# First eight slots of a one-core feature-interaction kernel: rows of slot 0 spread by TensorE, first tile handled in halves, layer 1 one slot ahead until slot 7

### Which function is being tuned?

```python
e = jnp.stack([tbl_0[ids[:, 0]], ..., tbl_23[ids[:, 23]]], axis=1)   # (2048, 24, 16)
Xk = X0 = e
for W in (W0, W1, W2):                                               # each to 64 rows
    Wr = W.reshape(F_, Xk.shape[1], W.shape[1])
    Xk = jnp.einsum('bfd,bhd,fho->bod', X0, Xk, Wr)
    outs.append(Xk.sum(axis=2))
h = jnp.concatenate([concat(outs), dense_ctx], axis=1)
h = jnp.maximum(h @ W_top1 + b_top1, 0.0)
h = jnp.maximum(h @ W_top2 + b_top2, 0.0)
y = h @ W_top3
```

### What does the change do?

Slot 0's `x1w` is no longer loaded by DMA: TensorE multiplies `x1` by a selection matrix `rows_of` and ScalarE copies the four parts from PSUM. Tile 0 is split in two halves of dimensions, turned with a signal after half, and copied out by ScalarE (first half) and VectorE (second half). Layer 1 of slot 1 stands behind the spread of slot 0; layer 1 of slot 2 moves into slot 1; in slots 2 to 7, layer 1 of slot q+1 (not q+2) is computed in slot q. Slot 7 computes both slot 8 and slot 9; from slot 8 on the order is as before. Tiles 2 to 5 are turned at the ends of slots 2, 4, 6 and 7. Slots 1 and up are still loaded by the eight DMAs.

```diff
+        def turned_early(q):
+            if q == 1:
+                return 1
+            return (q + 3) // 2 if q % 2 == 1 and q >= 9 and (q + 3) // 2 < TILES else None
+        def turned_late(q):
+            return {2: 2, 4: 3, 6: 4}.get(q)
+        def sums_ahead(q):
+            return q + 2 if 8 <= q and q + 2 < SLOTS else None
+        def sums_of_next(q):
+            return q + 1 if 2 <= q <= 7 else None
+        def sums_before(q):
+            return 0 if q < 0 else q + 2 if q <= 6 else min(q + 3, SLOTS)
...
-            for p in range(SLOTS):
+            for p in range(1, SLOTS):
                 load_x1w(p)
...
+            def copy_x1w(h, out):
+                act.wait_ge(x1_spread, h + 1)
+                nc.scalar.activation(x1w[:, 0, h, :], out.rearrange("p k c -> p (k c)"), copy).then_inc(x1w_spread, 1)
...
+            def spread_x1(h, out):
+                for k in range(2):
+                    m = nc.tensor.matmul(out[:, k, :], rows_of[64 * k:64 * k + 64, h, :], x1[64 * k:64 * k + 64, 0, :], start=True, stop=True)
+                m.then_inc(x1_spread, 1)
...
             def slot(q):
...
+                pe.wait_ge(x1_copied, sums_before(q - 1) if q else 2)
                 contract(q, 0)
                 contract(q, 1)
...
-                if plain:
-                    pe.wait_ge(turn_copied, p // 2 + 1)
+                if p or p1:
+                    pe.wait_ge(turn_copied, (p or p1) + 1)
                     pe.wait_ge(multiplied, products_of(n))
-                    add_pairs(p, 0, n % 2)
+                    add_pairs(p or p1, 0, here)
...
                 collect_x0t(q)
                 contract(q, 2)
                 contract(q, 3)
-                if plain:
-                    layer1(p, 0)
+                if p1:
+                    pe.wait_ge(squared, 3 * p1 + 1)
+                    add_pairs(p1, 1, here)
+                if p or p1:
+                    layer1(p or p1, 0, into)
...
                 spread_x0(n + 2)
-                if plain:
+                if p or p1:
                     pe.wait_ge(multiplied, products_of(n + 1))
-                    add_pairs(p, 1, (n + 1) % 2)
+                    add_pairs(p or p1, 1 if p else 2, other)
...
                 contract(q, 7)
-                if plain and t is not None:
-                    layer1(p, 1)
+                if p and t:
+                    layer1(p, 1, into)
+                if p1:
+                    layer1(p1, 1, into)
+                    layer1(p1, 2, into)
...
+                if q == 7:
+                    pe.wait_ge(x1_copied, 9)
+                    layer1(9, 0, into)
+                    pe.wait_ge(squared, 29)
+                    add_pairs(9, 2, here)
+                    layer1(9, 1, into)
...
-            add_pairs(0, 0, 0)
-            add_pairs(0, 1, 1)
+            pe.wait_ge(turn_helped, 1)
+            add_pairs(0, 0, ring[0])
+            add_pairs(0, 1, ring[1])
             pe.wait_ge(squared, 1)
-            add_pairs(0, 2, 0)
-            layer1(0, 0)
-            layer1(0, 1)
-            add_pairs(1, 0, 1)
-            layer1(0, 2)
...
+            for c in range(3):
+                layer1(0, c, 0)
             spread_x0(0)
+            spread_x1(0, pair)
+            spread_x1(1, ring[1])
+            pe.wait_ge(x1w_spread, 1)
+            spread_x1(2, pair)
+            pe.wait_ge(x1w_spread, 2)
+            spread_x1(3, ring[1])
+            pe.wait_ge(x1w_spread, 3)
+            add_pairs(1, 0, pair)
...
             for q in range(SLOTS):
                 slot(q)
-                if q == 0:
-                    pe.wait_ge(diag_done, 1)
-                    turn(1)
-                    pe.wait_ge(multiplied, products_of(2))
-                    sums_at_once(2, 0)
```

More of the change, by code:

```diff
@@ L140, in loads_of @@
         def loads_of(q):
[L142 to L152, removed]
+            return 32 * (q // 2 + q % 2)
+        def turned_early(q):
[10 more added lines that the diff above has]
+            return 0 if q < 0 else q + 2 if q <= 6 else min(q + 3, SLOTS)
         block = ctx.enter_context(nc.Block())
@@ L220, in split_hi, with copy_turned_rows, copy_turned @@
                 nc.scalar.activation(parts[:, :, 0:F], emb[:, t % 2].rearrange("p f d -> p d f"), copy).then_inc(hi_done, 1)
-            def copy_turned(t):
-                act.wait_ge(turned, t + 1)
+            def copy_turned_rows(t, r):
                 for odd in range(2):
                     rows = pair[64 * odd:64 * odd + TURNED].rearrange("p k (j r g b) -> p r g (k j) b", r=4, g=G, b=CB)
[L227 to L231, removed]
+                    cols = x0p[64 * (r % 2):64 * (r % 2) + TURNED, t % 2, r // 2, :]
+                    last = nc.scalar.activation(cols.rearrange("p (g j e b) -> p e g j b", g=G, e=2, b=CB)[:, odd],
+                                                rows[:, r], copy)
+                return last
+            def copy_turned(t, half):
+                act.wait_ge(turned, t + 1)
+                copy_turned_rows(t, 2 * half)
+                copy_turned_rows(t, 2 * half + 1).then_inc(turn_copied, 1)
             def square(p, c, b):
@@ L292, in copy_out2 @@
                     first = g * GP * SB + k * half
-                    nc.scalar.activation(z12[H:2 * H, first:first + half], misc[0][H * k:H * k + H, 0:half], copy)
+                    nc.scalar.activation(z12[H:2 * H, first:first + half], out[H * k:H * k + H, 0:half], copy)
                 nc.scalar.activation(z12[0:H, g * GP * SB:(g + 1) * GP * SB], gram[0:H, 0, :], copy).then_inc(z12_copied, 1)
@@ L328, in slot @@
             def slot(q):
-                t, sums, p, n = tile_turned_in(q), sums_of(q), q + 2, FGS * q
-                nb = q // 8 - 1
+                n, nb = FGS * q, q // 8 - 1
+                p, p1, t, t2 = sums_ahead(q), sums_of_next(q), turned_early(q), turned_late(q)
+                here, other = ring[n % 2], ring[(n + 1) % 2]
                 if q >= 1:
                     copy_x2(q - 1)
-                if sums == "plain":
-                    square(p, 0, n % 2)
+                if p or p1:
+                    square(p or p1, 0, here)
                 if q >= 1:
                     copy_x2t(q - 1)
+                if p1:
+                    square(p1, 1, here)
                 diagonals(q)
-                if q == 0:
-                    split_hi(1)
-                if t is not None and t <= 4:
+                if q in (1, 9):
                     split_hi(t)
@@ L345, in slot @@
                     hidden2(nb, n % 2)
[L346 to L349, removed]
+                if p:
+                    square(p, 1, other)
+                if p1:
+                    square(p1, 2, other)
+                if t:
+                    copy_turned(t, 0)
+                    if q == 1:
+                        for c in range(3):
+                            square(2, c, other)
+                        copy_x1(2, 0)
+                    copy_turned(t, 1)
                 elif q >= 1:
                     copy_gram(q - 1, 0)
+                if p1:
+                    copy_x1(p1, (q + 1) % 2)
                 if q >= 9 and q % 8 == 1:
@@ L355, in slot @@
                     copy_y(nb, (n + 1) % 2)
-                if sums == "late":
-                    square(p, 0, (n + 1) % 2)
-                    square(p, 1, n % 2)
+                if t:
+                    if p:
+                        square(p, 2, here)
                     copy_gram(q - 1, 0)
[L360 to L366, removed]
+                    if p:
+                        copy_x1(p, (q + 1) % 2)
                     copy_gram(q - 1, 1)
                 else:
+                    if q == 7:
+                        square(9, 0, other)
                     if q >= 1:
                         copy_gram(q - 1, 1)
-                    if sums == "plain":
-                        square(p, 2, n % 2)
-                        copy_x1(p)
-                if q >= GP and q % GP == 0:
-                    copy_out2(q // GP - 1)
+                    if q == 7:
+                        square(9, 1, here)
+                        square(9, 2, here)
+                        copy_x1(9, 0)
+                        split_hi(5)
+                        copy_turned(5, 0)
+                        copy_turned(5, 1)
+                    if p:
+                        square(p, 2, here)
+                        copy_x1(p, (q + 1) % 2)
+                if q >= GP and q % GP == 0:
+                    copy_out2(q // GP - 1, here[:, 0, :] if q == 4 else misc[0])
+                if t2:
+                    split_hi(t2)
+                    copy_turned(t2, 0)
+                    copy_turned(t2, 1)
                 if q >= 8 and q % 8 == 0:
                     copy_sum1(q // 8 - 1)
-                if q % 2 == 0 and q >= 6 and q // 2 + 2 < TILES:
+                if q % 2 == 0 and q >= 10 and q // 2 + 2 < TILES:
                     split_hi(q // 2 + 2)
[L381 to L385, removed]
```

(211 more changed lines are left out.)

65 lines of the change are left out of this document (32 added, 33 removed).

### Where does the old version spend its time?

One profiled execution on the slowest core, in us unless ns is written; L12 is line 12 of the kernel. 1 busy time (PEld: TensorE's weight loads), 2 busy tenths in 40 slices (PEclk: granted clock), 3 DMA queues, 4 the chain that ended last, 5 costly groups with the idle time before them and its releaser, 6 DMA issues.

```text
span 754.4 us, 11020 instructions
## 1 busy us (share of the span) xinstructions
PE 688.7 (91%) x4265; PEld 293.2 (39%) x4265; DVE 494.5 (66%) x468; ACT 379.9 (50%) x726; POOL 363.9 (48%) x388
## 2 busy tenths in 40 slices
PE   1168798989999999999999999999999999999987
PEld 0012233344434443344444444444444344353442
DVE  4007387785788568487888568487888558477930
ACT  1051455465565565456565655546564655545432
POOL 6777777767777472725656472715665000000000
PEclk9997899999999999999999999999999999999999
DMA  7038264656666536355656535356665535255500
GB/s 127 7 45 180 32 128 96 123 113 117 122 119 119 114 50 120 72 115 116 120 117 118 116 63 121 57 115 117 118 117 117 112 75 117 41 104 113 111 1 1
DMA packets 56578, 73.30 MB, mean 97 GB/s; under 512 B 16742, under 2 KB 23534, under 8 KB 56510
## 3 DMA queue, kind: packets, MB, share of 16 engines
q1 hardware_dynamic: 44237, 69.42, 46.5%
q0 software_dynamic: 12288, 3.17, 4.0%
HBM read 5.43 MB, written 0.01 MB: 7 GB/s over the span
## 4 chain that ended last, share of the span: by engine, by line
PE 85%; DVE 4%; ACT 3%; POOL 3%; issue 2%; SPq 1%; DMA 1%; ACTq 0%; DVEq 0%
PE acc L542 43%; PE acc L532 11%; PE misc L565 6%; PE ring L518 5%; PE ring L592 4%; PE ring L525 3%; DVE prod L434 3%; POOL emb L203 3%; PE misc L574 3%; PE misc L557 2%; PE misc L509 2%; PE ring L583 2%; PE ring L584 2%; PE misc L549 1%; SPq L185 1%
## 5 line engine op out<-in xcount | busy, mean ns | idle before, releaser
L434 DVE TENSOR_TENSOR prod<-ring,x1w 128x1024 f32<-128x1024 f32 x384 | 443.1, 1216 | 168.6 <-PE ring L518 158.3
L203 POOL DMA_INDIRECT emb<-in_table,idx x384 | 363.7, 947 | 215.2 <-issue 114.0
L542 PE MATMUL acc<-prod,w 128*64 128x512 f32 x1536 | 374.7, 605 | 7.0 <-DVE prod L434 4.8
L238 ACT ACTIVATE squares<-ring 120x1024 f32<-120x1024 f32 x96 | 98.2, 1025 | 132.2 <-PE ring L525 132.2
L542 PEld LDWEIGHTS acc<-prod,w 128*64 128x64 f32 x1536 | 95.6, 136 | 174.8 <-issue 130.2
L532 PE MATMUL acc<-squares,w 120*64 120x512 f32 x384 | 101.6, 618 | 1.2 <-ACT squares L238 1.2
L270 ACT ACTIVATE diag<-misc,own_row 128x192 f32<-128x192 f32 x256 | 83.2, 455 | 8.9 <-PE misc L549 8.9
L282 ACT ACTIVATE gram<-misc 128x416 f32<-128x416 f32 x64 | 57.8, 905 | 55.9 <-PE misc L565 54.3
L565 PEld LDWEIGHTS misc<-diag,x2t 128*64 128x64 f32 x1024 | 53.0, 135 | 36.6 <-issue 35.7
L229 ACT ACTIVATE x0p<-misc 48x256 fp32r<-48x256 f32 x128 | 48.4, 378 | 19.4 <-PE misc L509 18.1
L565 PE MATMUL misc<-diag,x2t 128*64 128x104 f32 x1024 | 57.5, 253 | 0.7 <-ACT x2t L262 0.7
(11 more groups left out here) (53 smaller groups left out, 274.8 us busy)
## 6 DMA issues: line engine op xcount, KB each, us to landing
x1w<-x SPq DMA_DIRECT2D x256, 256.0 KB, 5.3
emb<-in_table,idx POOLq DMA_INDIRECT x384
wt<-in_wt SPq DMA_DIRECT2D x1, 512.0 KB, 5.9
w<-in_w SPq DMA_DIRECT2D x1, 384.0 KB, 4.4
w<-in_w SPq DMA_DIRECT2D x2, 192.0 KB, 5.1
wt1a<-in_wt SPq DMA_DIRECT2D x1, 256.0 KB, 4.9
idx<-in_ids SPq DMA_DIRECT2D x1, 180.0 KB, 3.6
wt1b<-in_wt SPq DMA_DIRECT2D x1, 128.0 KB, 4.6
```

The costliest lines, as they stand in the source:

```text
L203: nc.gpsimd.indirect_dma_start(out=emb[:, t % 2, f, :], out_offset=None, in_=x["tables"][f], in_offset=bass.IndirectOffsetOnAxis(ap=idx[:, ...
L238: nc.scalar.activation(squares[:, c, :], ring[b][0:ONE].rearrange("p k c -> p (k c)"), ACT.Square)\
L434: nc.vector.tensor_tensor(prod[:, (STEPS * q + s) % NZ, :], ring[n % 2].rearrange("p k c -> p (k c)"), x1w[:, q % 2, h, :], ALU.mult).then ...
L542: m = nc.tensor.matmul(acc[q % 2][H * k:H * k + H, :], w1[:, h * FGS + f, :], z[:, k * BLK:(k + 1) * BLK], start=s == 0, stop=s == STEPS - 1)
```

### How long did it take before?

| what | value |
|---|---|
| median of three runs | 755.79 us (755.33 to 756.82) |
| the profiled execution's own time | 756.2 us |
| its span in the profile | 754.4 us |
| TensorE matmul busy | 688.7 us, 91% |
| VectorE busy | 494.5 us, 66% |
| ScalarE busy | 379.9 us, 50% |
| TensorE's share of the chain that ended last | 85% |
| last of 24 gathers of tile 0 landed | 34.07 us |
| TensorE busy from 36 to 44 us | 4.03 of 8 us |
| TensorE busy from 66 to 86 us | 15.25 of 20 us |
| TensorE busy from 300 to 700 us | 398.54 of 400 us |
| square of 120x1024, ScalarE, mean of one | 1.025 us |
| product of 128x1024, VectorE, mean of one | 1.216 us |

### What did the forecast say?

TensorE was taken to bound the kernel after the start. Slot 7 would end near 268 us against 230 us, 38 us lost; some microseconds for the lowered clock made 41 us, hence 797 us, range 776 to 818 us.

### Faster or slower?

Run time went up by 8.2%.

The changed kernel takes 818.17 us (816.98 to 820.05, four runs), the kernel before beside it 755.56 us (755.07 to 756.82). The ratio is 1.0822, 95% interval 1.0805 to 1.0839: slower by 62.6 us. The profiled execution's span is 815.2 us.

A forecast was written before the change was run, and what follows sets the result against it.

The forecast's parts named there:

- The loop: Slots 2 to 7: x1 of one slot to x1 of the next, through loads and TensorE work, 27.5 us a slot, 165 us.
- The start: Slots 0 and 1: gain from ScalarE copies and the halved first tile; x1 of slot 2 put at 91 us.
- slot 0's waiting: Slot 0: the fourth product's wait after x1 was copied falls from 15.1 us to about 5 us.
- the halved tile: At the start: splitting the first tile in halves gives about 3 us.
- The forecast's rival: Whole kernel: loads land in about 9 us, TensorE stays the bound, 15 us profit remain, 742 us; chance of faster 0.10.
- `x1` of slot 2: End of the start: x1 of slot 2 copied at 91 us.
- load term: Slots 2 to 7: from x1 copied until the fourth part lands, 15.1 us a slot.
- TensorE term: Slots 2 to 7, behind the pair sums: contractions, layer 1, spreads, turns and gram, some 10.5 us a slot.
- three microseconds for all slots: Slots 2 to 7: idle stretches repeated in each slot lower the granted clock, raising the 38 us loss to 41 us.
- The tail: From x1 of slot 8 at 256 us to slot 7's end, with slot 9's layer 1, near 268 us.

### Why the forecast of slower was right, and its size short

The change was forecast to cost 41 us (797 us) and cost 62.6 us (818.17 us against 755.56 us). The loop that was named as the cause is the cause; the time came out where the range of 776 to 818 us ended, and the cost was half as large again as forecast.

**Main cause: from slot 2 to slot 7, `x1` is ready only one slot ahead, and its load is no longer hidden.** Eight DMAs of 256 KB spread a slot's `x1` over the four parts of `x1w`. VectorE's fourth product, the first that needs the last part, starts 14.8 us after `x1` was copied, and only when it is done is the buffer free that the next slot's layer 1 begins in. So each slot is a loop of loads and TensorE work in series, 30.3 us against 19.9 us before. When the loads of slots 3 to 8 were made independent of `x1`, the order of every engine kept, five loops fell from 150.6 to 105.4 us and the time from 818.17 to 771.61 us. When these loads were halved, the stretch from copy to fourth product fell by 6.6 to 7.0 us where it was waited for, and the loop by 6.7 us on average; the time was 783.05 us.

**The start was a gain, as forecast, and smaller.** With only the halved first tile and slot 0's rows spread by TensorE, the kernel took 750.4 us, 6.5 us less than the kernel before beside it (756.94 us). The forecast had put 10 us on slot 0's waiting and 3 us on the halved tile. Nearly all of it came, since slot 0's fourth product started some 12 us earlier, but by the timelines about half was used up by slot 1's layer 1, which now comes before slot 0's contractions. The forecast's rival, that some 15 us of the start would remain as profit (742 us; 755.8 less 15 is 741), thus falls twice: in size, and because the loads did not land in 9 us. In the whole change, `x1` of slot 2 was copied at 93.80 us, forecast 91 us.

**The loop was mis-sized.** I put it at 27.5 us; six loops took 181.6 us, not 165 us, and this is most of the error of 21 us. Its load term was right (15.1 us against 14.5 to 15.2 us). Its TensorE term, 10.5 us, is 11.5 us at the full clock: six contractions 5.5 us, layer 1 2.8 us and the rest 3.2 us, where I had put 5.2, 2.6 and 3 us. (These add up to 10.7 us, and the loop's terms to 27.4 us; the slips are too small to matter.) The rest is the clock. I had seen 0.84 between 44 and 66 us and added three microseconds for all slots. In fact the work behind the wait ran near half speed in five of the six loops (granted clock 0.54 over 5.9 us in one of them), so that TensorE's term was 13.5 to 14.1 us there: 2.0 to 2.6 us a loop, 12.0 us in all. The sixth loop, slot 5's, took 27.9 us and its TensorE term 11.5 us: contractions were still running from slot 4, so there was no idle stretch ahead of the sums. Filling TensorE's idle time brought the term back to 11.5 us in one loop that was read, and took 9.7 us off the five.

**The tail was short by 3.6 us.** From `x1` of slot 8 to the end of slot 7 I had 12 us, measured 15.6 us (275.36 to 290.99). By its timeline slot 9's three squares and pair sums alternate there, and the turn of tile 5 waited 2.36 us for VectorE's split.

The errors add up: 2.8 us at slot 2, 16.6 us in the loops, 3.6 us in the tail, less the 3 us that I had put on for the clock, is 20 us of the 21 us. What no run separates is the rest of the loss: with the loads of slots 3 to 8 made independent of `x1`, the changed kernel was still 21.2 us over the kernel with the new start alone (771.61 against 750.4 us). Between the `x2` copies of the two traces, slot 1 ends 4.1 us earlier, slot 2, whose loop still waits for `x1`'s own loads in that run, takes 12.7 us more (34.9 against 22.2 us), slots 3 to 6 take 4.4 us more, and slot 7, with layer 1 of two slots, 8.9 us more (27.3 against 18.5 us). That division is read from two traces, and not shown by an experiment.

### What carries over to other kernels?

Before a producer is moved closer to its consumer, add up the whole path between them, load included, and compare it with the stage that has to hide it: here 14.8 us of loads and 11.5 to 14 us of work don't fit into a slot of 20 us. Look for the buffer that closes the loop: not the last step of a slot waited for the loads, but the next slot's first one, through a PSUM buffer that the fourth product holds. Another buffer alone would probably not have opened the loop, since the fourth contraction, which needs the same product, stands ahead of layer 1 in TensorE's order; no run tests that. A wait that repeats in every stage can cost more than itself: here TensorE's work behind it took 2.0 to 2.6 us longer in five of six loops. Count that once for each repeat.

### What did the runs show of the hardware?

- The repeated wait lowered the clock of an engine that was busy most of the time, and filling the idle time gave part of it back. Over the six loops TensorE was busy for 138.05 of 181.60 us at a mean granted clock of 0.82; with ten more matmuls in each slot, for 152.23 of 176.20 us at 0.92; over five loops with the loads made independent of `x1`, for 98.66 of 105.50 us at 0.98.
- A DMA of 256 KB landed 5.2 us after its issue (median of the eight in the loop from 125 to 141 us), and one of 128 KB 3.2 us after its issue (median of eight in a loop of the half-sized loads). Eight in a row, from the end of the copy to the fourth product, took 14.5 to 15.2 us and 7.9 to 8.3 us, so at these two sizes this path is nearly proportional to bytes. In the Trainium skill, "SBUF — State Buffer", section "The DMA setup-cost knee", it is said that about 2 us of a transfer don't scale with its bytes. By the two landing times here, twice 3.2 less 5.2 gives an estimate of 1.2 us, with other loads in the queue; no run measured a transfer by itself, and for this queue the measured times decide.
